# Expert weights of the second projection: read from the resident table at a register's address

## The edit

The second weights move to the end of an expert's row, and the copy takes only what lies ahead of them: first weights and both biases, 644 of 1156 values. TensorE loads the tile's expert number into a register at the head of each step, and the four matmuls of `down` read the second weights in `ew` at an address made from it. All eight buffers `ewc` now have memory of their own.

```diff
-W1_AT, W2_AT, B1_AT, B2_AT, EW = 0, F, F + FC * D, F + FC * D + FC, F + FC * D + FC + D
+W1_AT, B1_AT, B2_AT, W2_AT, EW = 0, F, F + FC, F + FC + D, F + FC + D + FC * D
+CW = W2_AT
...
-        ewc_own = sb("ewc_own", [P, UNROLL - 4, EW])
+        ewc_own = sb("ewc_own", [P, UNROLL, CW])
...
-        act_flat, qb_flat = actT.rearrange("p s c n -> p (s c n)"), qb.rearrange("p c n -> p (c n)")
-        ewc = ([ewc_own[:, u, :] for u in range(UNROLL - 4)]
-               + [act_flat[:, u * EW:(u + 1) * EW] for u in range(3)] + [qb_flat[:, 0:EW]])
+        ewc = [ewc_own[:, u, :] for u in range(UNROLL)]
...
-                    sp.dma_start(ewc[t.ahead], ew[:, bass.ds(e, 1), :].squeeze(1)).then_inc(ewc_in[t.ahead], 16)
+                    sp.dma_start(ewc[t.ahead], ew[:, bass.ds(e, 1), 0:CW].squeeze(1)).then_inc(ewc_in[t.ahead], 16)
...
-                def down(i, n):
+                def expert(i, n):
+                    return pe.value_load(eid[0:1, bass.ds(Tile(i, n).k, 1)], min_val=0, max_val=NE - 1)
+
+                def down(i, n, e):
...
                     for c in range(FC):
                         last = mm(bank[4 + t.parity][:, 0:D], hT[:, t.slot, c * P:(c + 1) * P],
-                                  ewc[t.ahead][:, W2_AT + c * D:W2_AT + (c + 1) * D], start=c == 0, stop=c == FC - 1)
+                                  ew[:, bass.ds(e, 1), W2_AT + c * D:W2_AT + (c + 1) * D].squeeze(1),
+                                  start=c == 0, stop=c == FC - 1)
...
                 def step(i, n):
+                    e = expert(i, n)
                     if left(i, n + 2):
                         turn(i, n + 2)
                     if left(i, n + 1):
                         up(i, n + 1)
-                    down(i, n)
+                    down(i, n, e)
```

More of the change, by code:

```diff
@@ L300, in _ @@
             sp.dma_start(eb1r[:, :], eb1_d.rearrange("e (c p) -> (e c) p", p=P)).then_inc(eb_in, 16)
-            sp.dma_start(ew[:, :, B2_AT:EW], eb2_d.unsqueeze(0).broadcast_to([P, NE, D])).then_inc(ew_in, 16)
+            sp.dma_start(ew[:, :, B2_AT:W2_AT], eb2_d.unsqueeze(0).broadcast_to([P, NE, D])).then_inc(ew_in, 16)
             sp.dma_start(ew[:, :, W1_AT:W1_AT + F], ew1_d.rearrange("e p f -> p e f")).then_inc(ew_in, 16)
             for e in range(NE):
-                sp.dma_start(ew[:, e, W2_AT:B1_AT].rearrange("p (c d) -> p c d", d=D),
+                sp.dma_start(ew[:, e, W2_AT:EW].rearrange("p (c d) -> p c d", d=D),
                              ew2_d[e, :, :].rearrange("(c p) d -> p c d", p=P)).then_inc(ew_in, 16)
@@ L995, in take_y @@
                     v.tensor_tensor(out=ysb[:, bass.ds(t.k, 1), :].squeeze(1), in0=bank[4 + t.parity][:, 0:D],
-                                    in1=ewc[t.ahead][:, B2_AT:EW], op=ALU.add).then_inc(y_ready, 1)
+                                    in1=ewc[t.ahead][:, B2_AT:W2_AT], op=ALU.add).then_inc(y_ready, 1)
                 take_x(0, 0)
```

## The computation

```python
def ffn(x):                                   # called twice, before and after the attention
    probs = softmax(x @ router_W + router_b)  # 2048 x 8
    top1  = argmax(probs)
    h = relu(x @ W1[e] + b1[e])               # 128 -> 512, for the token's expert e = top1
    y = h @ W2[e] + b2[e]                     # 512 -> 128
    return probs[top1] * y

x = x + 0.5 * ffn(layernorm(x))
x = x + attention(layernorm(x))
x = x + 0.5 * ffn(layernorm(x))
```

## The kernel as it stood

| what | before |
|---|---|
| median of 3 runs | 296.97 us (294.27 to 300.38) |
| the profiled execution's own span | 264.7 us |
| busy: PE matmul, PE weight load | 210.5 us (80%), 166.2 us (63%) |
| busy: VectorE, ScalarE, GpSimd | 114.6, 116.5, 139.1 us (43, 44, 53%) |
| chain that ended last, by engine | PE 43%, DMA 16%, GpSimd 10%, VectorE 10%, SyncE's queue 10%, issue 5% |
| DMA moved | 45.32 MB, of it 39.06 MB on the queue of the direct copies |

### Profiler output for the unedited kernel

One profiled execution on the slowest core, in us unless ns is written; L12 is line 12 of the kernel. 1 busy time (PEld: TensorE's weight loads), 2 busy tenths in 40 slices (PEclk: granted clock), 3 DMA queues, 4 the chain that ended last, 5 costly groups with the idle time before them and its releaser, 6 DMA issues.

```text
span 264.7 us, 4482 instructions
## 1 busy us (share of the span) xinstructions
PE 210.5 (80%) x1471; PEld 166.2 (63%) x1471; DVE 114.6 (43%) x441; ACT 116.5 (44%) x311; POOL 139.1 (53%) x199
## 2 busy tenths in 40 slices
PE   6788669999899475799979999889869999888000
PEld 2564259999787123777844776854339999887000
DVE  4749112222221082756678789665712222222051
ACT  1620016565553017589768966323015656544000
POOL 4811377777777349832222344210277777777530
PEclk9999879999999899689999999999799999999655
DMA  6999999999831240000000001111499999831164
GB/s 164 289 319 247 316 378 369 381 374 360 329 67 55 74 114 0 4 0 0 2 0 0 0 5 40 40 42 40 187 332 392 385 358 388 329 51 56 43 198 119
DMA packets 30723, 45.32 MB, mean 171 GB/s; under 512 B 3728, under 2 KB 22192, under 8 KB 30704
## 3 DMA queue, kind: packets, MB, share of 16 engines
q1 hardware_dynamic: 27760, 39.06, 41.5%
q0 software_dynamic: 2944, 6.04, 8.1%
HBM read 11.69 MB, written 6.16 MB: 67 GB/s over the span
## 4 chain that ended last, share of the span: by engine, by line
PE 43%; DMA 16%; POOL 10%; DVE 10%; SPq 10%; issue 5%; ACT 4%; DVEq 0%; POOLq 0%
PE bank L694 10%; DMA Xg<-xn_scratch,srcu 10%; PE bank L706 9%; POOL y_scratch L443 6%; PE bank L830 5%; SPq L304 5%; PE bank L821 4%; DMA xnT<-y_scratch 3%; PE bank L687 2%; POOL Xg L437 2%; PE bank L765 2%; PE bank L789 2%; DMA y_scratch<-ysb,dstu 2%; DVE x L1011 2%; PE bank L654 2%
## 5 line engine op out<-in xcount | busy, mean ns | idle before, releaser
L437 POOL DMA_INDIRECT Xg<-xn_scratch,srcu x46 | 44.5, 967 | 23.6 <-issue 10.4
L443 POOL DMA_INDIRECT y_scratch<-ysb,dstu x46 | 45.2, 982 | 14.0 <-issue 12.2
L504 ACT ACTIVATE hT<-bank,ewc_own 128x128 f32<-128x128 f32 x96 | 27.4, 368 | 55.7 <-PE bank L694 54.6
L629 PE MATMUL bank<-ones_bf 128*128 128x512 bf16 x148 | 40.2, 422 | 7.3 <-DMA y_scratch<-ysb,dstu 3.4
L629 PEld LDWEIGHTS bank<-ones_bf 128*128 128x128 bf16 x148 | 15.1, 110 | 26.1 <-issue 6.5
L379 POOL TENSOR_SCALAR vin<-mv 128x4 f32<-128x4 f32 x16 | 3.6, 224 | 51.6 <-DVE mv L900 51.1
L504 ACT ACTIVATE hT<-bank,actT 128x128 f32<-128x128 f32 x72 | 20.5, 368 | 15.5 <-PE bank L694 15.5
L694 PE MATMUL bank<-xT,ewc_own 128*128 128x128 f32 x192 | 26.7, 285 | 0.0
L706 PE MATMUL bank<-ewc_own,hT 128*128 128x128 f32 x192 | 25.4, 275 | 0.0
L694 PEld LDWEIGHTS bank<-xT,ewc_own 128*128 128x128 f32 x192 | 24.7, 201 | 0.0
L706 PEld LDWEIGHTS bank<-ewc_own,hT 128*128 128x128 f32 x192 | 23.4, 192 | 0.0
(11 more groups left out here) (141 smaller groups left out, 353.8 us busy)
## 6 DMA issues: line engine op xcount, KB each, us to landing
ewc_own<-ew SPq DMA_DIRECT2D x24, 578.0 KB, 4.8
actT<-ew SPq DMA_DIRECT2D x18, 578.0 KB, 4.5
qb<-ew SPq DMA_DIRECT2D x4, 578.0 KB
ew<-in_L_ffn_W_dram SPq DMA_DIRECT2D x1, 2048.0 KB, 11.3
ew<-in_L_ffn_W_dram SPq DMA_DIRECT2D x8, 256.0 KB, 7.0
xn_scratch<-xn SPq DMA_DIRECT2D x8, 256.0 KB, 2.7
xnT<-y_scratch SPq DMA_DIRECT2D x8, 256.0 KB, 3.8
x<-in_L_attn_x_dram SPq DMA_DIRECT2D x4, 256.0 KB, 3.8
```

Of the source, the lines that this page charges most:

```text
L437: g.indirect_dma_start(out=Xg[:, k % UNROLL, :], out_offset=None, in_=xn_scr, in_offset=bass.IndirectOffsetOnAxis(ap=srcu[:, k:k + 1], axis=0)
L443: g.indirect_dma_start(out=y_scr, out_offset=bass.IndirectOffsetOnAxis(ap=dstu[:, k:k + 1], axis=0), in_=ysb[:, k, :], in_offset=None).the ...
L504: last = A(hT[:, t.slot, c * P:(c + 1) * P], bank[2 + t.parity][:, c * P:(c + 1) * P], ACT.Relu, bias=ewc[t.ahead][:, B1_AT + c:B1_AT + c ...
L629: mm(bank[2][:, :], ones_bf[:, :], bc(ones_bf[:, :].unsqueeze(1), [P, 4, P]), start=True, stop=True)
```

## Expected

The prediction took GpSimd to bound the expert stages until TensorE, at 2.5 us a tile, ran 7.3 us late per stage: 14.5 us for two, less 1 us for smaller copies, about +13.5 us, 310 us, between 296 and 333 us.

## Timing with the edit

Run time went up by 1.6%.

| | before | after |
|---|---|---|
| median of 4 runs | 297.94 us (294.27 to 300.38) | 301.49 us (299.22 to 302.53) |
| ratio to before | | 1.0163, 95% interval 1.0089 to 1.0237 |
| longer measurement, 12 runs of the changed kernel | 295.93 us | 298.15 us; 1.0093, interval 1.0049 to 1.0136 |
| the profiled execution's own span | 264.7 us | 297.5 us |
| DMA moved, and its packets | 45.32 MB, 30,723 | 33.28 MB, 30,724 |

The change makes the kernel slower, by 0.9% in the longer measurement. The spans of the two profiled executions do not fit that at all: they differ by 32.8 us, the times by 3.6 us. So the first thing to settle is what the trace of before stands for.

A forecast was written before the change was run, and what follows sets the result against it.

The forecast's parts named there:

- About 0.6 us of register load and address work stays exposed per tile: TensorE's stream in the expert stages: half of 1.32 us hides behind queued matmuls, 0.6 us stays, making a tile 2.5 us.
- slack of 0.27 us a tile: TensorE in the expert stages: under 0.27 us exposed per tile, 2.17 us allowed against 1.90 us, leaves GpSimd the bound.
- GpSimd bounds the expert layers, and TensorE has 2.17 us a tile: Expert stages: gathers and scatters take 2.57 us a tile while both run; TensorE's 22 tiles may take 47.75 us.
- The smaller copy gives 1 us: Weight copies, 578 KB to 322 KB: the removed traffic ends no wait on the chain, so 1 us saved in all.
- The rival: TensorE's sequencer runs ahead, under 0.27 us of load exposed, GpSimd still bounds: about 296 us; within 2% had 0.26.

The follow-up runs named there:

- the load alone: Kernel before with only a register load of the tile's expert added at the head of each TensorE step, value unused: 296.63 us, 1.0013 of before.

## Review

### Why the prediction was wrong: the direction held, the size did not

The main cause of the measured outcome: the register instructions that TensorE runs for each of 46 tiles cost 0.9% (1.0093 of before, interval 1.0049 to 1.0136). With the load and the addresses made once per layer, every tile reading the first tile's expert, and the reads of the resident table and the small copies kept, the kernel took 0.9980 of before (0.9935 to 1.0025). With the tiles written out in place of loops the change cost about the same, 299.39 us against 296.19 us.

- "About 0.6 us of register load and address work stays exposed per tile" is the step that failed, a term some ten times too large. It was half of the 1.32 us that SyncE took for a load and an address. On TensorE the load took 0.31 us in the median and each of a tile's four address instructions 0.05 us, and little of that shows in the time: 0.0093 x 295.93 = 2.75 us over 46 tiles, 0.06 us a tile (0.03 to 0.09 by the interval). Where nothing held a tile up, the changed kernel's tiles stood 1.90 us apart, as before, so the register work ran beside queued matmuls. With 0.06 us in place of 0.6 us the prediction's own sum stays within its slack of 0.27 us a tile and gives 296 us, no slowdown; the two measurements gave 2.2 and 3.6 us more by their medians. So that the direction held was in part luck: a term far too large stood against a slack that the timed executions do not have.
- "GpSimd bounds the expert layers, and TensorE has 2.17 us a tile" held in the first trace of before only. That trace's span was 264.7 us, while the kernel took 297 us; the text ahead of the prediction put the 32 us outside the trace. That reading was wrong: traced again, the kernel before had a span of 294.7 us in an execution of 296.44 us, so only 1.7 us lies outside. In 82 further executions of it the span was 291.4 to 301.0 us, 1.7 to 1.8 us less than the time, so the first trace stands for none of them. The 30 us are standstills inside the expert layers, stretches in which TensorE, ScalarE, VectorE and GpSimd all wait (148.6 us in place of 117.2 us), and in such an execution GpSimd waits 41.0 us for outputs. The slack was read from one kind of execution and the result added to the time of another. (GpSimd's two groups with 0.30 us behind each instruction make 2.55 us a tile, not 2.57; nothing hung on that.)
- "The smaller copy gives 1 us": nothing measurable. With small copies and the second weights read from one fixed row of the table the kernel took 1.0014 of before (0.9962 to 1.0067), and with no weight copies at all 0.9921. That they end no wait on the chain was right. The packets stayed at 30,724; only bytes fell.
- The rival, that the sequencer hides the load and the time is 296 us, had the mechanism of an undisturbed tile. The measured 301.49 us lies between it and the forecast, inside the range of 296 to 333 us, and within 2% of before, to which the prediction gave 0.26.

What stays open is how the instructions cost their 0.06 us a tile, given that a tile that nothing holds up hides them. One place shows a cost directly, and there it is the addresses: before the last tile of a layer TensorE waits for ScalarE, and the last two second projections start 1.49 to 1.50 us apart in both layers of all three traces with addresses made per tile, but 1.39 to 1.40 us apart in both layers of the eight others, with the load alone and with one load per layer among them. That is 0.1 us per layer, 0.2 of the 2.75 us. With the load alone, without address arithmetic, the kernel took 1.0013 of before (0.9967 to 1.0059), an interval that does not settle the share of the two in the whole. In the runs without register work per tile all tiles read one row of the table, so a cost of reading another row for each tile is not separated from that of the instructions. Two further loads per tile on SyncE, where nothing used them, cost 2.8%, but they delayed the copies too.

What causes the standstills is open as well. The change does not cause them, as the unchanged kernel traced again has them; nor do the copies (with none left they stay) or the loops (with the tiles written out they stay). A branch whose target is not loaded stalls the engine, says the Trainium skill, "Runtime: NRT & Kernel Launch", in "Instruction fetch mechanics"; here the kernel before with its tiles written out, without such branches, stands still as before and took 296.19 us (0.9927 of before), so branches are not the cause. The Trainium skill, "NOTIFIC — the notification-queue block", says in "Overflow: three behaviours, one of which stalls the engine" that the block that records events holds its producers back when its internal queues fill, so recording can slow an engine. One observation would go with strained recording: the page of the first trace gives a time to landing for the weights' copies (4.8 and 4.5 us), and the pages of all later traces of both kernels give none. Whether recording causes the standstills, no run tested. Every run of the experiments has a recorded span, so if it does, executions without recording may be shorter.

### What to carry to other kernels

Before a slack is read from a trace, compare its span with the times that it is to explain; 32 us of difference was a question, and a second trace of the unchanged kernel answered it. A register load and an address per tile can hide behind queued matmuls almost whole (0.06 us stayed where 0.6 us was assumed), so price them by the interval between tiles and not by what the same load takes on another engine (a median of 0.31 us here on TensorE, 0.86 us on SyncE). Fewer bytes on copies bought nothing that could be measured. Making the load and the addresses once per layer saved the 0.9%; once for several tiles of the same expert was not tried.

### What the runs showed of the hardware that was not expected

- Idle stretches of 3 to 7 us on ScalarE and VectorE, ended by something that the profile can't name, in the first 16 or so of the 23 tiles of each layer, in every trace but the first; often the two are released within 0.2 us of each other. In one of them SyncE's instructions ended in steps of about 0.7 us. The standstills end about where SyncE's loads and GpSimd's gathers, which run ahead of the tiles, have run out: in the second trace of before the second layer's last gather starts at 260.63 us, its last load at 260.9 us, and the last long wait for an output ends at 263.01 us. No run tested whether that is more than coincidence.
- A matmul's row does not say when its signal was sent: the first projection's row at 41.38 us ends at 42.44, and VectorE, which waited for matmuls earlier than that one, went on at 45.96 us. Whether the signal came late or the engine was held back, the trace does not tell. The Trainium skill, "Perfetto Trace Analysis", "Summary: the profiler window per engine type", says that TensorE's ends are estimated and that the passing of the signal is hidden; this trace agrees, in that no row fills the 3.5 us between.
- The end of a layer shows the address work where TensorE has to wait for ScalarE: the last two second projections start 1.49 us apart in the changed kernel and 1.40 us in the second trace of before. Timelines of the two:

```profile
277.88 1.06 PE L708 MATMUL bank<-ew,hT 128*128 x8
...
279.37 1.15 PE L708 MATMUL bank<-ew,hT 128*128 x8 [0.44 <-ACT hT L503]
```

```profile
275.14 1.06 PE L706 MATMUL bank<-actT,hT 128*128 128x128 f32 x8
276.54 1.16 PE L706 MATMUL bank<-actT,hT 128*128 128x128 f32 x8 [0.34 <-ACT hT L504]
```
